# The first step of a fused attention and feed-forward kernel laid out anew, and the exponentials copied one chunk sooner

### What is the reference?

```python
h = relu(layernorm(x))                      # x: 64 graphs x 128 nodes x 256
mask = adj + eye(128) > 0
for l in range(3):                          # 3 layers
    si = h @ attn_w[l, :256];  sj = h @ attn_w[l, 256:]
    s = si[:, :, None] + sj[:, None, :] + attn_b[l]
    s = where(s >= 0, s, 0.2 * s);  s = where(mask, s, -inf)
    agg = softmax(s, -1) @ h
    y = layernorm(h + agg) * g1[l] + beta1[l]
    ff = gelu(y @ W1[l] + b1[l]) @ W2[l] + b2[l]      # 256 -> 1024 -> 256
    h = layernorm(y + ff) * g2[l] + beta2[l]
out = x + h
```

### What does the change do?

The first step of layer 0 gets its own bodies on VectorE and GpSimd and its own order on ScalarE and TensorE.

- VectorE: the residual and statistics of group 1 go from before the step to behind its first `split_g`; the dot products of group 2 come before them. Those of group 3 keep their engine and are done behind the scores of group 2. The whole low part of W2 is ready earlier in the step.
- The scores of group 3 are made as those of groups 0 to 2 are (TensorE spreads the `sj` through PSUM, VectorE adds the mask to them), and no longer through a store to and a broadcast load from DRAM followed by ScalarE additions. The spread rows go to the half of `F` that is free, not to `T`.
- GpSimd adds the two pairs of rows and makes the `hres` of group 0, in place of VectorE.
- ScalarE: the exponentials of group 2 go from chunk 4 to chunk 6, the normalisation of group 1 from chunk 2 to 4, its affine step from 3 to 5; the features of groups 3 and 4 move to chunks 2 and 7. TensorE transposes `h` of group 1 in chunk 5; the exponentials of group 2 are transposed and aggregated in the second step.
- In every step after the first, TensorE transposes the exponentials after `w1` of chunk 5 and not 6, and ScalarE copies them (`copy_eT`) in chunk 5 and not 6, ahead of `add_si`.
- The adjacency of group 2 is loaded before the rows of the weights.

```diff
@@ -295,10 +295,10 @@
                 sp.dma_start(dst[:, :, :], src.rearrange("l (k p) -> p l k", p=P),
                              allow_slow_non_contiguous=True).then_inc(s_const2, 16)
             load_x(3)
+            load_adj(2)
             load_rows(0, s_rows)
             load_aw(1, s_rows)
             load_rows(1, s_rows)
-            load_adj(2)
             load_adj(3)
             with sp.Fori(HEAD, ITEMS) as n:
                 load_x(n)
@@ -383,7 +383,27 @@
                 pool.wait_ge(s_res, 16 * (g + 1))
                 nc.gpsimd.tensor_tensor(xs[:, g, :, :], xs[:, g, :, :], xin[:, :, :], ALU.add).then_inc(o_ready, 1)
+            def first_body():
+
+                split_g(0, 0)
+                pool.wait_ge(s_rows, 16 * ROWS)
+                for l in range(2):
+                    nc.gpsimd.tensor_tensor(row(l, CB), row(l, CB), row(l, B2), ALU.add).then_inc(cb_ready, 1)
+                rstd1(1)
+                pool.wait_ge(n1_done, GPI)
+                pool.wait_ge(cb_ready, 2)
+                pool.wait_ge(t_ready, GPI * 3)
+                nc.gpsimd.tensor_tensor(hres[0][:, :, :], xin[:, :, :], row4(0, G1), ALU.mult).then_inc(hres_steps, 1)
+                pool.wait_ge(hres_steps, 1)
+                nc.gpsimd.tensor_tensor(hres[0][:, :, :], hres[0][:, :, :], row4(0, CB), ALU.add).then_inc(hres_steps, 1)
+                split_h(1, 1)
+                rstd(4, mv0, in_mv, ve0, rs0, in_rs)
+                split_g(0, KH - 1)
+
             def body(l, i, p):
+                if l == 0 and isinstance(i, int) and i == 0:
+                    first_body()
+                    return
                 nxt, prev = at(l, i, 1), at(l, i, -1)
                 split_g(at(l, i, 0), 0)
                 if nxt is not None:
@@ -432,18 +452,18 @@
             def add_si(n, p):
                 act.wait_ge(s_copied, n + 1)
-                act.wait_ge(sj_loaded, 16 * (n - 2))
+                act.wait_ge(sj_loaded, 16 * (n - 3))
                 for q in range(GPI):
                     nc.scalar.activation(t[:, :, q], t[:, :, q], ACT.Identity, bias=ssc[:, p, q:q + 1]).then_inc(t_ready, 1)
             def store_sj(n, g):
                 act.wait_ge(dots_done, 2 * GPI * (n + 1))
-                after(act, sj_loaded, 16 * (n - 3))
+                after(act, sj_loaded, 16 * (n - 4))
                 nc.scalar.dma_start(sj_dram, sij[:, g, GPI:2 * GPI]).then_inc(sj_stored, 16)
             def load_sj(n):
-                act.wait_ge(sj_stored, 16 * (n - 2))
+                act.wait_ge(sj_stored, 16 * (n - 3))
                 act.wait_ge(exp_done, GPI * n)
                 nc.scalar.dma_start(t[:, :, :].rearrange("p j q -> p (j q)"),
                                     sj_dram.rearrange("j q -> (j q)").partition_broadcast(P)).then_inc(sj_loaded, 16)
@@ -522,12 +542,24 @@
                 for c in range(KH):
                     gelu(n, l, c)
                     start = l == 0 and isinstance(i, int) and i == 0
-                    if c == 1 and start:
-                        features(3)
+                    if start:
+                        if c == 2:
+                            features(3)
+                        if c == 4:
+                            normalise1(nxt)
+                        if c == 5:
+                            affine_h(nxt, 0, 1)
+                        if c == 6:
+                            exps(far)
+                            copy_eT(far)
+                        if c == KH - 1:
+                            features(4)
+                            exps(last)
+                        continue
                     if c == 1:
                         if last_of_layer(l, i):
                             w1_hi_part(l + 1, 0, 2)
-                        if first_of_layer(l, i) and not start:
+                        if first_of_layer(l, i):
                             w2_hi_part(l, 4, 5)
                     if c == 2 and nxt is not None:
                         normalise1(nxt)
@@ -537,22 +569,20 @@
                         if nxt is not None:
                             affine_h(nxt, layer(l, i, 1), 1 - p)
                     if c == 4:
-                        if start:
-                            exps(far)
                         if last is not None:
                             load_sj(last)
                         if input_group(l, i, 4) is not None:
                             features(input_group(l, i, 4))
                     if c == 5:
+                        if far is not None:
+                            copy_eT(far)
                         if last is not None:
                             add_si(last, 1 - p)
                         if last_of_layer(l, i):
                             w1_hi_part(l + 1, 2, 5)
-                        if first_of_layer(l, i) and not start:
+                        if first_of_layer(l, i):
                             w2_hi_part(l, 5, KH)
                     if c == 6:
-                        if far is not None:
-                            copy_eT(far)
                         if last_of_layer(l, i):
                             w1_hi_part(l + 1, 5, 7)
                             w2_hi_part(l + 1, 0, 4)
@@ -822,23 +852,51 @@
             dve.wait_ge(in_bn, GPI * 4)
             dve.wait_ge(in_nmr, 3)
             aggregate0(3)
-            reciprocal(1)
-            residual(1, 1)
-            dve.wait_ge(mv1_done, GPI)
-            statistics1(1)
-            dve.wait_ge(bn1, GPI * 2)
-            dve.wait_ge(rs1_steps, 2)
-            aggregate1(1)
             w2_lo(0, 0, 2)
             dots(2, 2, 0)
             copy_s(2, 2, 0, 0)
+            reciprocal(1)
             minus_mean(3)
-            mask(3)
+
+            def first_body(rows_s):
+
+                split_g(0, 1)
+                residual(1, 1)
+                dve.wait_ge(mv1_done, GPI)
+                statistics1(1)
+                dve.wait_ge(bn1, GPI * 2)
+                dve.wait_ge(rs1_steps, 2)
+                aggregate1(1)
+                split_g(0, 2)
+                w2_lo(0, 2, 4)
+                scores(2, rows_s)
+                split_g(0, 3)
+                dots(3, 3, 0)
+                split_g(0, 4)
+                w2_lo(0, 4, KH)
+                statistics0(4)
+                dve.wait_ge(in_bn, GPI * 5)
+                dve.wait_ge(in_nmr, 4)
+                aggregate0(4)
+                split_g(0, 5)
+                mask(3)
+                big_mask(3)
+                copy_s(3, 3, 1, 0)
+                split_g(0, 6)
+                reciprocal(2)
+                scores(3, rows_s)
+                minus_mean(4)
+                mask(4)
+                dve.wait_ge(cb_ready, 2)
+                dve.wait_ge(hres_steps, 2)
+                h_rows(1, 1, 0)
             def body(l, i, p):
                 n, nxt, far, last, prev = at(l, i, 0), at(l, i, 1), at(l, i, 2), at(l, i, 3), at(l, i, -1)
                 new = input_group(l, i, 4)
-                start = l == 0 and isinstance(i, int) and i == 0
+                if l == 0 and isinstance(i, int) and i == 0:
+                    first_body(F[:, 1, :, :])
+                    return
                 for c in range(KH):
                     if c == 3 and prev is not None:
                         dve.wait_ge(bn2, GPI * (prev + 1))
@@ VectorE, body: the branches of "start" go, for the first step is first_body now @@
...
-                        if start:
-                            dve.wait_ge(s_rows, 16 * ROWS)
-                            add_rows(0)
-                            add_rows(1)
-                            dve.wait_ge(cb_ready, 2)
-                            h_rows(n, p, l, xin)
                         if nxt is not None:
                             h_rows(nxt, 1 - p, layer(l, i, 1))
...
@@ -1055,22 +1102,30 @@
             def body(l, i, p):
                 n, nxt, far, prev = at(l, i, 0), at(l, i, 1), at(l, i, 2), at(l, i, -1)
                 first = isinstance(i, int) and i == 0
+                start = first and l == 0
+                second = l == 0 and isinstance(i, int) and i == 1
                 for c in range(KH):
                     w1(n, p, l, c, first)
-                    if c == LAG and l == 0 and isinstance(i, int) and i == 0:
-                        pe.wait_ge(r_done, GPI * 2)
-                        sj_rows(far, T)
-                    if c == 6 and far is not None:
+                    if start and c == KH - 1:
+                        pe.wait_ge(t_ready, GPI * 3)
+                        sj_rows(3, F[:, 1, :, :])
+                    if second and c == 1:
+                        aggregate(nxt, nxt)
+                    if second and c == LAG:
+                        pe.wait_ge(t_ready, GPI * 4)
+                    if c == 5 and far is not None and not start:
                         transpose_e(far)
-                    if c == KH - 1 and far is not None:
+                    if c == KH - 1 and far is not None and not start:
```

(25 more changed lines are left out.)

### What does the profiler show before the change?

One profiled execution on the slowest core, in us unless ns is written; L12 is line 12 of the kernel. 1 busy time (PEld: TensorE's weight loads), 2 busy tenths in 40 slices (PEclk: granted clock), 3 DMA queues, 4 the chain that ended last, 5 costly groups with the idle time before them and its releaser, 6 DMA issues.

```text
span 1274.7 us, 26889 instructions
## 1 busy us (share of the span) xinstructions
PE 1235.1 (97%) x7940; PEld 1117.0 (88%) x7940; DVE 1153.1 (90%) x2988; ACT 1061.1 (83%) x1938; POOL 573.3 (45%) x536
## 2 busy tenths in 40 slices
PE   4789999999999999999999999999999999999997
PEld 4678898889889989999999999998999999999996
DVE  7889999999999899989998999899989988998755
ACT  5689899898988898888888888888888888888852
POOL 2334445444544444445344434443554555454642
PEclk9889999999999999999999999999999999999999
DMA  8112111111200004000000000000111121121112
GB/s 208 57 42 59 34 34 41 58 33 33 92 9 9 10 18 121 9 8 17 8 8 8 17 8 9 16 11 10 42 50 41 48 67 49 41 62 53 42 34 83
DMA packets 58187, 51.05 MB, mean 40 GB/s; under 512 B 13456, under 2 KB 51216, under 8 KB 58128
## 3 DMA queue, kind: packets, MB, share of 16 engines
q1 hardware_dynamic: 44880, 38.17, 10.1%
q10 hardware_dynamic: 13248, 12.16, 3.3%
HBM read 41.83 MB, written 8.48 MB: 39 GB/s over the span
## 4 chain that ended last, share of the span: by engine, by line
PE 73%; DVE 10%; issue 9%; POOL 3%; ACT 2%; DVEq 1%; DMA 1%; ACTq 0%; POOLq 0%; SPq 0%
PE F L1031 32%; PE U L1006 32%; PE T L981 5%; PE T L990 3%; DVE junk L588 1%; PE T L974 1%; DVE Glo L704 1%; DVE st L600 1%; DVE xs L751 1%; POOL Hlo L366 1%; POOL rs L348 1%; DVE xs L743 1%; DVE st L693 1%; POOL Glo L371 1%; DVE r L686 1%
## 5 line engine op out<-in xcount | busy, mean ns | idle before, releaser
L1031 PE MATMUL F<-W2hi,Ghi 128*128 128x256 f32 x1536 | 443.9, 289 | 6.1 <-DVE Glo L704 5.3
L1031 PE MATMUL F<-W2lo,Ghi 128*128 128x256 f32 x1536 | 429.7, 280 | 0.0
L1031 PE MATMUL F<-W2hi,Glo 128*128 128x256 f32 x1536 | 429.3, 279 | 0.0
L495 ACT ACTIVATE G<-U,b1c 128x512 f32<-128x512 f32 x384 | 264.5, 689 | 156.1 <-PE U L1006 152.1
L371 POOL TENSOR_TENSOR Glo<-G,Ghi 128x512 fp32r<-128x512 f32 x96 | 135.4, 1411 | 419.8 <-ACT Ghi L497 419.8
L1031 PEld LDWEIGHTS F<-W2hi,Ghi 128*128 128x128 f32 x1536 | 290.7, 189 | 22.5 <-issue 9.1
L1031 PEld LDWEIGHTS F<-W2lo,Ghi 128*128 128x128 f32 x1536 | 290.8, 189 | 12.9
L1031 PEld LDWEIGHTS F<-W2hi,Glo 128*128 128x128 f32 x1536 | 290.4, 189 | 0.0
L704 DVE TENSOR_TENSOR Glo<-G,Ghi 128x512 fp32r<-128x512 f32 x288 | 199.3, 693 | 85.7 <-ACT Ghi L497 85.4
L497 ACT ACTIVATE Ghi<-U,b1c 128x512 fp32r<-128x512 f32 x384 | 263.5, 686 | 0.0
L1006 PE MATMUL U<-Hhi,W1hi 128*128 128x512 f32 x768 | 244.2, 399 | 2.0 <-ACT Hhi L516 2.0
(11 more groups left out here) (86 smaller groups left out, 1810.4 us busy)
## 6 DMA issues: line engine op xcount, KB each, us to landing
t<-sj_dram ACTq DMA_DIRECT2D x45, 256.0 KB, 3.1
xs<-in_x_dram SPq DMA_DIRECT2D x16, 512.0 KB, 4.3
xin<-in_x_dram SPq DMA_DIRECT2D x16, 512.0 KB, 3.8
out_dram<-xs SPq DMA_DIRECT2D x15, 512.0 KB, 4.6
adjin<-in_adj_dram SPq DMA_DIRECT2D x16, 256.0 KB, 2.8
W1raw<-in_L_gnn_W_dram SPq DMA_DIRECT2D x3, 1024.0 KB, 8.8
W2raw<-in_L_gnn_W_dram SPq DMA_DIRECT2D x3, 1024.0 KB, 11.3
rows<-in_L_gnn_attn_w_dram SPq DMA_DIRECT2D x3, 256.0 KB, 6.1
```

The source lines that it names most:

```text
L495: nc.scalar.activation(G[:, c % 2, :], U[:, c % 2, :], ACT.Gelu, bias=b1c[:, l, c:c + 1]).then_inc(gelu_done, 1)
L1031: last = nc.tensor.matmul(F[:, p, b, d0:d0 + D], g[:, toks], w[:, c, :], start=(c == 0 and q % PER == 0 and at_ == 0), stop=(c == KH - 1 a ...
```

### How fast was the old version?

| what | value |
|---|---|
| median time (3 runs) | 1276.54 us (1276.42 to 1278.33) |
| the profiled execution | 1276.71 us, its span 1274.7 us |
| TensorE busy | 1235.1 us, 97% of the span |
| VectorE, ScalarE, GpSimd busy | 90%, 83%, 45% |
| granted TensorE clock, whole span | 0.992 |
| TensorE busy from 40 to 50 us, granted clock | 4.84 us, 0.79 |
| TensorE busy from 60 to 70 us, granted clock | 5.48 us, 0.81 |
| TensorE busy from 80 to 200 us | 120.00 us of 120, clock 1.00 |

### Did it help?

The edit hardly moved the run time (+0.43%).

| kernel | median us | lowest to highest | against before |
|---|---|---|---|
| before | 1276.83 | 1276.42 to 1278.33 | |
| changed | 1282.19 | 1281.2 to 1284.93 | 1.0043, 95% interval 1.0033 to 1.0053 |

Each was timed six times. The changed kernel is 5.4 us slower. Its profiled execution has a span of 1280.9 us, 6.2 us more than that of before.

The account below looks back on a forecast made before the run. TensorE was taken to bound the kernel, with slack only in the first step. Starting 5 us sooner, with some 2.5 us lost to the clock in about half of cases, gave a 4.3 us gain: 1272.2 us, range 1268.0 to 1275.5.

Parts of the forecast that it names:

- The second wait: First step: TensorE's 3.99 us wait for a GELU chunk's low part goes, as VectorE sheds 4.3 us of work.
- the count to 65.5 us: First step: counting chunks forward puts the transposed exponentials of group 2 at about 65.5 us.
- ScalarE's tail: ScalarE, end of first step: copy, table loads, GELUs, features and exponentials take 11.3 us; TensorE waits about 3 us twice.
- a gain of 4.3: Whole kernel: gain taken between 5 us sooner and some 2.5 us lost to the clock in about half of cases.
- The first wait: First step: TensorE's 5.10 us wait for group 2's dot products goes; the chunk chain starts about 5 us sooner.
- The way to lose that was named: Chunk 5, 47 steps: exponentials' transpose may wait for ScalarE's copies of next h; 0.2 us each, 9 us, about 1281 us.
- the main line of the forecast: Steady steps: the earlier copy saves nothing, as TensorE is never idle there.

Follow-up runs that it names:

- both edits: Changed kernel with rows and hres of group 0 at the end of VectorE's first step, and GELUs of chunk 7 before copying group 2's transposed exponentials: 1272.08 us.

### Why was the prediction wrong?

The forecast was 1272.2 us, within 1268.0 to 1275.5; measured were 1282.19 us, 10.0 us above it and 5.4 us slower than before.

**The main cause.** GpSimd was given the addition of the rows and `hres` of group 0 (7.3 us of work by its rows: 1.79 + 2.83 + 2.71), and did it beside VectorE's dot products and low parts, whose results TensorE waits for. Those VectorE instructions stood still meanwhile: dot products of 1.47, 0.95, 0.94 and 2.60 us for 0.42, low parts of GELU chunks of 1.77 and 1.76 us for 0.68, the low part of W2 2.28 us for 1.22. In sum these are 7.5 us more VectorE time in one chain. Of it, 1.05 us (one dot product) belongs to the low part of chunk 0, which GpSimd made before as well; 4.3 us (0.53 + 0.52 + 1.09 + 2.18) belong to the work that was moved; and 2.1 us (1.08 + 1.06) to GpSimd's old work on the low part of `h` of group 1, which the late chain of VectorE now met. The 1.08 us hung on 0.3 us: in an execution of a variant with the same program up to there, GpSimd began at 60.85 and not at 60.02 us, and the low part at 60.32 us took 0.68 us. Shown by time: with the moved work back on VectorE, at the end of its first step, the kernel took 1274.06 us, and up to the transposes of the exponentials only the 1.05 us and 0.63 us on one low part were left; with the same work on GpSimd, but after its part of `h`, it took 1273.26 us.

The trace of the kernel before showed this in nearly every step. Of its 384 dot products 43 took 1.25 to 1.57 us where the median is 0.42, and each of the 43 ran beside GpSimd's low part of chunk 0. Timeline of VectorE and of GpSimd in the kernel before, one of these pairs:

```profile
106.08 1.51 DVE L588 SCALAR_TENSOR_TENSOR junk<-xs,rows 128x256 bf16<-128x256 f32 x1
```

```profile
106.01 1.30 POOL L371 TENSOR_TENSOR Glo<-G,Ghi 128x512 fp32r<-128x512 f32 x1 [4.80 <-ACT Ghi L497]
```

There it did no harm: TensorE has no idle time from 80 to 200 us. In the first step too, VectorE's row additions at 60.31 us took 1.85 us for two, beside GpSimd's low part of `h` (58.46 to 61.54 us), and with VectorE alone they took 0.76 us. The Trainium skill, page "SBUF — State Buffer", section "Who interferes with whom", has the rule: "A DVE instruction with two SBUF inputs contends with a GpSimd instruction that reads SBUF", and the one that comes second waits for the whole of the other. These traces agree: the low part of chunk 3 and the dot product behind it ended 0.56 and 0.29 us after the GpSimd instruction beside them, about the 0.68 and 0.42 us that each takes alone. By the same page an instruction with at most one input in SBUF is free of it, and so it was: four additions of scores, with one input in PSUM and one in SBUF, took 1.24 us beside GpSimd's row additions, 1.22 us without.

**The step that failed.** The prediction said of TensorE's wait of 3.99 us for a low part: "The second wait goes too, since VectorE no longer does 4.3 us of row sums and hres of group 0 there." It put the price of that work on GpSimd at nothing, without a reason. The work was not free: it came back as VectorE time, and TensorE waited 1.84 and 3.25 us in the place of the 3.99. It is the term that was missing from the count to 65.5 us for the transposed exponentials, which came at 74.56 us. That the count was right otherwise is shown by the runs without the moved work there: from the first W1 to the transposes are 28.57 us with it on VectorE's end and 28.51 us with it later on GpSimd, which from the changed kernel's first W1 at 36.76 us is 65.3 us. The kernel before, given this part alone, got slower by 3.1 us (1276.52 to 1279.59).

**The clock doubled it.** The prediction allowed 2.5 us in half of the cases, for waits in ScalarE's tail only; 5 us less half of 2.5 are 3.75 us, and it took a gain of 4.3. Of the 9.2 us by which the transposes came later than with the work on VectorE's end, 4.7 us were waits of TensorE and 4.5 us clock: after a wait of 1.84 us the matmuls slowed to half near 56.7 us, and after one of 3.25 us they ran at half from 64.3 to 70.3 us. From 40 to 90 us the changed kernel spent 17.2 us at 1.2 GHz (13.8 before), the one with the work on VectorE's end 3.4 us.

**The first wait did go.** The 5.10 us for the dot products of group 2 are no longer there: the first W2 chunk ran at 42.95 us, forecast 42.5, and at full clock.

**ScalarE's tail was sized well.** Forecast were 11.3 us from the transposed exponentials to the third W1 of the second step, measured 11.82. It is a cost of its own: with the GELUs of chunk 7 ahead of the copy it is 9.26 us, and with both edits the kernel took 1272.08 us against 1274.06. The prediction counted that cost, so it is no part of the error.

**The second step loses a little more.** The changed kernel was 4.7 us late at the third W1 of the second step (49.62 against 44.90 us), but 6.3 us late at the end of the span, counted from the first W1: TensorE waited 0.62 us at 91.46 and 0.79 us at 113.73 us for a low part of VectorE and for a GELU of ScalarE. That these two enter the steady steps late is argued from the releasers, not tested. The variant with the work on VectorE's end kept only 2.8 of its 4.5 us in this way. The forecast had no such term; it is about the 1.9 us by which that variant still lies above 1272.2.

**The way to lose that was named was the wrong one.** The sooner transposes and copies of the exponentials were to cost up to 0.2 us in each steady step. With all steps after the first of the kernel before changed so, and nothing else, the time was 1276.36 against 1276.52 us: nothing, as the main line of the forecast had it.

### What carries over to other kernels?

Work given to GpSimd is not free to VectorE. Before moving it, list the VectorE instructions that will run beside it, and where they read two inputs from SBUF and somebody waits for them, add to their chain what is left of the GpSimd instruction when they start (2.3 us of the 2.71 us `hres` instruction for the dot product that took 2.60 us for 0.42); place the work beside an idle stretch or PSUM-fed instructions of VectorE instead. Which of the two comes first can hang on a few tenths of a microsecond, so leave room. And look for long instructions, not for idle time: a blocked VectorE instruction shows as busy, so compare the longest of a group with its median (1.57 against 0.42 us for the dot products before the change).

### What did the runs show of the hardware?

- The same program up to the same instruction took 3.85 us more or less, 37.80 against 33.95 us from the first W1 to the transposes. The two executions part behind one wait of 1.84 us: the half clock came 1.1 us after the matmuls had begun again in one (55.58 to about 56.7 us), and at once in the other (55.60 us). That shifted GpSimd's low part of `h` by 0.83 us, which decided whether VectorE's low part came first (1.07 us), and then the clock itself differed (0.67 and 1.00 from 60 to 70 us, 2.8 us).
- Behind a wait of 3.25 us W2 and W1 were slow at once in the changed kernel (0.58 us for 0.36 at 64.33 us, and 1.22 us for two at 78.41 us); with the work on VectorE's end the same W1 ran at full speed behind a wait of 3.25 us (0.72 us for two, at 70.59 us). What decides between the two levels in such cases stays open.
- The ten times of the kernel with the copy behind the GELUs of chunk 7 span 5.5 us, while the eight of the kernel with GpSimd's work later span 0.9 us.
